# Attention scores with the causal square folded: 192 instead of 256 score columns per two heads

## What was changed

In a causal square of 128 queries and 128 keys the first 64 queries (early) see the first 64 keys only. The change splits each head's score tile into a late part (64 queries, 128 keys) and an early part (64 queries, 64 keys). Two heads share a bank: the late parts of both stand in columns 0 to 127, one on each half of the partitions, and the early parts in columns 128 to 191. So a bank has 192 columns where it had 256. The mask product writes 128 columns a bank (64 to 191). The scores of a slot are 16 matmuls in the program with stationary tiles 64 wide, where there were 8 with tiles 128 wide. The maxima of a step are two reductions and not one (2 x 128 and 2 x 64 columns); the exponentials of a step are two of 128 columns and two of 64, where there were four of 128. Step one of the transposes has two transposes, step two has four: two late ones, and two of early parts of two banks together. VectorE copies the late parts (256 columns a step) and the early parts of the even banks (256 columns, 64 partitions, once a slot); ScalarE copies the early parts of the odd banks from partitions 64 to 127 to partitions 0 to 63, once a slot, after VectorE's last late copy. The attend product keeps its count and size and reads two pieces of 64 columns, of which the upper keys of the early half are zeros set once. The values of a pair are reordered by one more GpSimd copy, so that the order of the tokens is the same everywhere; ScalarE's copies of the key projection become four of 128 columns, where they were two of 256, and the copies of queries, of normalised rows and of the output write other patterns.

```diff
             def exps(k):
                 act.wait_ge(sm["max_done"], k + 1)
                 if k >= 4:
-                    act.wait_ge(sm["pt_done"], k - 3)
+                    act.wait_ge(sm["pt_done"], 2 * (k // 2) - 2)
                 for u in range(2):
-                    for s in range(2):
-                        ins = nc.scalar.activation(prob[:, k % 4, u, s, :],
-                                                   s_banks[:, 2 * (k % 2) + u, s * P:(s + 1) * P],
-                                                   ACT.Exp, bias=negm[:, k % 4, u, s:s + 1])
+                    g = 2 * (k % 2) + u
+                    nc.scalar.activation(p_late[:, k // 2 % 2, g, :], s_banks[:, g, 0:P],
+                                         ACT.Exp, bias=negm[:, k % 4, 0, u:u + 1])
+                    ins = nc.scalar.activation(p_early[:, k // 2 % 2, g, :], s_banks[:, g, P:P + HP],
+                                               ACT.Exp, bias=negm[:, k % 4, 1, u:u + 1])
                 ins.then_inc(sm["exp_done"], 1)
+
+            def copy_early_odd(q):
+                act.wait_ge(sm["pt_copied"], 2 * q + 2)
+                nc.scalar.copy(probT[0:HP, q % 2, 1:NG:2, 0, :],
+                               t_bank[HP:P, 2 * P:4 * P].rearrange("p (u s) -> p u s", u=2))\
+                    .then_inc(sm["pe_moved"], 1)
...
                 exps(k + 2)
                 exps(k + 3)
+                copy_early_odd(NW * i)
                 copy_v(i, par)
...
+            def values_apart(p, par):
+                pool.wait_ge(sm["v_stacked"], 16 * 2 * NG * (p + 1))
+                if p > 1:
+                    pool.wait_ge(sm["v_done"], p - 1)
+                nc.gpsimd.tensor_copy(VC[par][:, :, :].rearrange("p m (h j r) -> p m h j r", h=2, j=NJ),
+                                      VS[par][:, :].rearrange("p (j h r m) -> p m h j r", j=NJ, h=2, m=NM))\
+                    .then_inc(sm["v_apart"], 1)
...
             def maxes(k):
                 dve.wait_ge(sm["s_done"], k // 2 + 1)
-                V.tensor_reduce(negm[:, k % 4, :, :],
-                                s_banks[:, 2 * (k % 2):2 * (k % 2) + 2, 0:2 * P].rearrange("p u (s t) -> p u s t", s=2),
+                g = 2 * (k % 2)
+                V.tensor_reduce(negm[:, k % 4, 0, :], s_banks[:, g:g + 2, 0:P],
+                                axis=AX.X, op=ALU.max, negate=True)
+                V.tensor_reduce(negm[:, k % 4, 1, :], s_banks[:, g:g + 2, P:P + HP],
                                 axis=AX.X, op=ALU.max, negate=True).then_inc(sm["max_done"], 1)
 
             def copy_pt(k):
...
-                V.tensor_copy(probT[:, k % 4, :, :, :].rearrange("p u s t -> p (u s t)"), pt_bank(k)[:, :])\
+                g = 2 * (k % 2)
+                V.tensor_copy(probT[:, k // 2 % 2, g:g + 2, 1, :],
+                              t_bank[:, 0:2 * P].rearrange("p (u s) -> p u s", u=2))\
                     .then_inc(sm["pt_copied"], 1)
+
+            def copy_early_even(q):
+                V.tensor_copy(probT[0:HP, q % 2, 0:NG:2, 0, :],
+                              t_bank[0:HP, 2 * P:4 * P].rearrange("p (u s) -> p u s", u=2))\
+                    .then_inc(sm["pe_copied"], 1)
...
                 copy_pt(k + 1)
+                copy_early_even(NW * i)
...
                 for g in range(NG):
-                    T.matmul(s_banks[:, g, 0:2 * P], ident_b[:, :], mask_q[:, :, :].rearrange("p s t -> p (s t)"),
-                             start=True, stop=False)
-                for s in range(2):
-                    n = 2 * w + s
-                    for g in range(NG):
-                        rows = slice(32 * g, 32 * g + HD)
-                        ins = T.matmul(s_banks[:, g, s * P:(s + 1) * P], QC[par][rows, n, :],
-                                       KS[par][rows, :].rearrange("p (j n w) -> p n j w", j=NJ // KC,
-                                                                  n=2 * NM)[:, n],
-                                       start=False, stop=(s == 1))
+                    T.matmul(s_banks[:, g, HP:HP + P], ident_b[:, :], mask_q[:, :, :].rearrange("p s t -> p (s t)"),
+                             start=True, stop=True)
+                keys = KS[par][:, :].rearrange("p (j h n w) -> p n h j w", j=NJ // KC, h=2, n=NN)
+                for late in range(2):
+                    for s in range(2):
+                        n = 2 * w + s
+                        lo = HP * (1 - s if late else s)
+                        for g in range(NG):
+                            rows = slice(32 * g, 32 * g + HD)
+                            if late:
+                                ins = T.matmul(s_banks[lo:lo + HP, g, 0:P], QC[par][rows, 1, n, :],
+                                               keys[rows, n, :], start=False, stop=True, skip_group_check=True)
+                            else:
+                                ins = T.matmul(s_banks[lo:lo + HP, g, P:P + HP], QC[par][rows, 0, n, :],
+                                               keys[rows, n, 0], start=False, stop=True, skip_group_check=True)
                 ins.then_inc(sm["s_done"], 1)
 
             def transpose_probs(k):
                 pe.wait_ge(sm["exp_done"], k + 1)
+                q, half = divmod(k, 2)
                 if k:
-                    pe.wait_ge(sm["pt_copied"], k if pt_bank(k) is t_bank else k - 1)
+                    pe.wait_ge(sm["pt_copied"], k)
+                if q and half == 0:
+                    pe.wait_ge(sm["pe_copied"], q)
+                    pe.wait_ge(sm["pe_moved"], q)
                 for u in range(2):
-                    for s in range(2):
-                        ins = T.transpose(pt_bank(k)[:, (2 * u + s) * P:(2 * u + s + 1) * P],
-                                          prob[:, k % 4, u, s, :], ident_f[:, :])
+                    ins = T.transpose(t_bank[:, u * P:(u + 1) * P], p_late[:, q % 2, 2 * half + u, :],
+                                      ident_f[:, :])
+                if half:
+                    for u in range(2):
+                        ins = T.transpose(early_t(u), p_early[:, q % 2, 2 * u:2 * u + 2, :].rearrange("p u t -> p (u t)"),
+                                          ident_f[:, :])
                 ins.then_inc(sm["pt_done"], 1)
...
             def attend(i, w):
                 pe.wait_ge(sm["pt_copied"], 2 * (NW * i + w) + 2)
+                pe.wait_ge(sm["pe_copied"], NW * i + w + 1)
+                pe.wait_ge(sm["pe_moved"], NW * i + w + 1)
...
                     for g in range(NG):
+                        halves = probT[:, w % 2, g, :, :].rearrange("p e s -> p (e s)").rearrange(
+                            "p (x s) -> p x s", x=4)[:, s:4 - s:3 - 2 * s, :]
                         ins = T.matmul(out_b[32 * g:32 * g + 32, m * P:(m + 1) * P], V1[i % 2][:, m, g, b, :],
-                                       probT[:, (2 * w + g // 2) % 4, g % 2, s, :], start=True, stop=True)
+                                       halves, start=True, stop=True)
```

More of the change, by code:

```diff
@@ L23 @@
 NW = 4
+NN = 2 * NM
+HP = P // 2
+RH = RPH // 2
 def build_program(nc, x, ctx, Wq, bq, Wk, bk, Wv, bv, Wp, bp, w_fc, b_fc, w_proj, b_proj, out):
@@ L45, in build_program @@
         ones_b = sb("ones_b", [65, P], bf16)
-        mask_q = sb("mask_q", [P, 2, P], bf16)
+        mask_q = sb("mask_q", [P, 2, HP], bf16)
         col_i = sb("col_i", [P, P], i32)
         col_f = sb("col_f", [P, P])
-        colt_i = sb("colt_i", [P, P], i32)
-        colt_f = sb("colt_f", [P, P])
+        colt_i = sb("colt_i", [P, HP], i32)
+        colt_f = sb("colt_f", [P, HP])
         row_i = sb("row_i", [P, 1], i32)
@@ L92, in build_program @@
         KS = [sb(f"KS{n}", [P, NJ // KC * P]) for n in range(2)]
-        QC = [sb(f"QC{n}", [P, 2 * NM, P]) for n in range(2)]
+        QC = [sb(f"QC{n}", [P, 2, NN, HP]) for n in range(2)]
         VS = [sb(f"VS{n}", [P, NJ // KC * P // 2]) for n in range(2)]
+        VC = [sb(f"VC{n}", [P, NM, P]) for n in range(2)]
         w_rows = sb("w_rows", [P, 3, KC, E])
@@ L99, in build_program @@
         negm = sb("negm", [P, 4, 2, 2])
-        prob = sb("prob", [P, 4, 2, 2, P])
-        probT = sb("probT", [P, 4, 2, 2, P])
+        p_late = sb("p_late", [P, 2, NG, P])
+        p_early = sb("p_early", [P, 2, NG, HP])
+        probT = sb("probT", [P, 2, NG, 2, P])
         oT = sb("oT", [P, NJ, 2, 4, RPH])
@@ L140, in build_program @@
             bn1 ag1 eps1 pow1 xn_ready tx_done tx_copied tc_done tc_copied
-            proj_done proj_copied q_stacked k_stacked v_stacked q_apart bias_scaled
-            s_done max_done exp_done pt_done pt_copied av_done v_done v_copied
+            proj_done proj_copied q_stacked k_stacked v_stacked q_apart v_apart bias_scaled
+            s_done max_done exp_done zero_set pt_done pt_copied pe_copied pe_moved av_done v_done v_copied
             o_copied o_moved lden_done rden_done newton onrm_done y_done y_copied
@@ L171, in spread @@
             return ap.unsqueeze(2).to_broadcast([P, n, BLK])
```

(61 more changed lines are left out.)

6 lines of the change are left out of this document (3 added, 3 removed).

## What the kernel has to compute

```python
qh = (layernorm(x) @ Wq.T + bq).reshape(B, 16, 128, 16)      # B = 16
kh = (ctx @ Wk.T + bk).reshape(B, 16, 128, 16)
vh = (ctx @ Wv.T + bv).reshape(B, 16, 128, 16)
scores = einsum('bhqd,bhkd->bhqk', qh, kh) / 4
scores = where(triu(ones(128, 128), k=1), -inf, scores)      # causal
o = einsum('bhqk,bhkd->bhqd', softmax(scores), vh).reshape(B, 128, 256)
x = x + o @ Wp.T + bp
h = gelu(blockquant(layernorm(x)) @ blockquant(w_fc).T + b_fc)     # 1024 wide
x = x + blockquant(h) @ blockquant(w_proj).T + b_proj
```

## The kernel as it stood

| what | before |
|---|---|
| median of 3 runs | 271.31 us (271.07 to 271.72) |
| span of the profiled execution | 269.2 us |
| TensorE matmul busy | 229.3 us, 85%, 2256 records |
| VectorE busy | 200.8 us, 75% |
| ScalarE busy | 174.9 us, 65% |
| GpSimd busy | 112.7 us, 42% |
| exponentials | 256, mean 368 ns |
| row maxima | 64, mean 686 ns |
| copies of t_bank | 64, mean 687 ns |
| transposes of probabilities | 256, mean 286 ns |

### Profiler output for the unedited kernel

The page is one execution under the profiler, slowest core; times in us unless marked ns, Lnnn a source line. Parts: engine busy times, 40 slices in busy tenths (PEclk is TensorE's granted clock), DMA queues, the critical chain, the costliest instruction groups (busy, mean ns, idle before and its releaser), DMA issues.

```text
span 269.2 us, 6301 instructions
## 1 busy us (share of the span) xinstructions
PE 229.3 (85%) x2256; PEld 172.3 (64%) x2264; DVE 200.8 (75%) x439; ACT 174.9 (65%) x463; POOL 112.7 (42%) x113
## 2 busy tenths in 40 slices
PE   7877992998999999999999999889749579789963
PEld 7765762776677777777777877667427356456752
DVE  4432473678678979979979776787798999999970
ACT  1344672567967867876876876798835646478962
POOL 2700011003524624633642641441716474569893
PEclk9997997799999999999999999999998979799999
DMA  6681694044334234224225115213031000001111
GB/s 202 170 253 41 198 262 91 2 83 86 69 75 95 71 73 94 72 64 87 49 53 105 43 44 98 61 26 55 2 49 29 19 23 19 33 29 39 42 58 58
DMA packets 37662, 20.35 MB, mean 76 GB/s; under 512 B 12788, under 2 KB 37376, under 8 KB 37632
## 3 DMA queue, kind: packets, MB, share of 16 engines
q1 hardware_dynamic: 34560, 17.14, 27.5%
q10 hardware_dynamic: 3072, 2.82, 3.5%
HBM read 7.35 MB, written 2.10 MB: 35 GB/s over the span
## 4 chain that ended last, share of the span: by engine, by line
PE 48%; DVE 27%; issue 8%; SPq 6%; DMA 5%; POOL 2%; ACT 2%; ACTq 1%; DVEq 0%; POOLq 0%
PE bank L953 13%; PE bank L1015 8%; PE s_banks L1003 7%; DVE hrn L905 7%; DVE h_amax L888 6%; PE s_banks L997 5%; DVE probT L733 5%; PE bank L1057 5%; PE bank L1038 4%; DMA QS<-full 3%; DMA w_rows<-in_L_xattn_Wq 2%; SPq L249 2%; PE bank L929 2%; SPq L242 2%; POOL hq L628 1%
## 5 line engine op out<-in xcount | busy, mean ns | idle before, releaser
L392 ACT ACTIVATE prob<-s_banks,negm 128x128 f32<-128x128 f32 x256 | 72.9, 368 | 38.3 <-DVE negm L725 36.7
L725 DVE TENSOR_REDUCE negm<-s_banks 128x4 f32<-128x512 f32 x64 | 43.8, 686 | 29.4 <-PE s_banks L1003 29.1
L733 DVE COPY probT<-bank 128x512 f32<-128x512 f32 x64 | 43.9, 687 | 10.4 <-PE bank L1015 10.4
L1015 PE MATMUL bank<-ident_f,prob 128*128 128x128 f32 x256 | 41.5, 286 | 7.9 <-DVE probT L733 7.9
L628 POOL TENSOR_TENSOR hq<-hrn,h_mag 128x1024 bf16<-128x1024 f32 x16 | 30.6, 1912 | 24.5 <-DVE hrn L905 24.2
L1015 PEld LDWEIGHTS bank<-ident_f,prob 128*128 128x128 f32 x256 | 28.0, 143 | 16.2 <-issue 12.6
L953 PE MATMUL bank<-cT,wT 128*128 128x256 f32 x128 | 33.2, 406 | 0.0
L525 POOL TENSOR_TENSOR rs<-ve,neg_half 128x2 f32<-128x2 f32 x8 | 6.3, 790 | 56.3 <-DVE ve L678 56.0
L997 PE MATMUL s_banks<-mask_q,ident_b 128*128 128x256 bf16 x128 | 19.9, 280 | 10.0 <-POOL QC L553 5.1
L478 ACT ACTIVATE s_banks<-s_banks 128x512 f32<-128x512 f32 x32 | 18.0, 581 | 15.2 <-PE s_banks L1164 14.6
L953 PEld LDWEIGHTS bank<-cT,wT 128*128 128x128 f32 x128 | 25.1, 206 | 3.2
(11 more groups left out here) (114 smaller groups left out, 409.3 us busy)
## 6 DMA issues: line engine op xcount, KB each, us to landing
oden<-oT SPq DMA_DIRECT2D x64, 64.0 KB, 2.4
KS<-full SPq DMA_DIRECT2D x32, 64.0 KB, 2.3
VS<-full SPq DMA_DIRECT2D x64, 32.0 KB, 2.0
out<-full SPq DMA_DIRECT2D x16, 128.0 KB, 1.7
QS<-full SPq DMA_DIRECT2D x29, 64.0 KB, 2.3
X<-in_x ACTq DMA_DIRECT2D x1, 1536.0 KB, 7.7
cbuf<-in_ctx SPq DMA_DIRECT2D x6, 256.0 KB, 3.0
fc_rows<-in_L_ffn_w_fc SPq DMA_DIRECT2D x1, 1024.0 KB, 5.9
```

The costliest lines, as they stand in the source:

```text
L392: ins = nc.scalar.activation(prob[:, k % 4, u, s, :], s_banks[:, 2 * (k % 2) + u, s * P:(s + 1) * P], ACT.Exp, bias=negm[:, k % 4, u, s:s ...
L725: V.tensor_reduce(negm[:, k % 4, :, :], s_banks[:, 2 * (k % 2):2 * (k % 2) + 2, 0:2 * P].rearrange("p u (s t) -> p u s t", s=2), axis=AX.X ...
L733: V.tensor_copy(probT[:, k % 4, :, :, :].rearrange("p u s t -> p (u s t)"), pt_bank(k)[:, :])\
L1015: ins = T.transpose(pt_bank(k)[:, (2 * u + s) * P:(2 * u + s + 1) * P], prob[:, k % 4, u, s, :], ident_f[:, :])
```

## Timing with the edit

Run time went up by 4.0%.

| | before | after |
|---|---|---|
| median | 271.51 us (271.07 to 272.01, 4 runs) | 282.22 us (281.19 to 283.71, 4 runs) |
| ratio to before | | 1.0398, 95% interval 1.0343 to 1.0453 |
| span of the profiled execution | 269.2 us | 280.4 us |
| mean granted TensorE clock | 0.962 | 0.909 |
| TensorE matmul busy | 229.3 us, 85% | 223.2 us, 80% |

Some executions of these kernels took 1.5% and more above the fastest of the same kernel; the ratios leave those out, and where it matters the ratio of the medians of all runs stands beside them.

What follows compares the result with a forecast made beforehand. The prediction took TensorE to bound the attention: net -0.2 us a slot, -6 us over 32 slots, with about 1 us given back outside them, for 266.5 us, range 260 to 275 us.

Steps and rivals of the forecast that it cites:

- the head's extra work: Outside the slots: together with the longer copies of keys it gives back about 1 us.
- TensorE is the limit, so the sum is its work in a slot times 32 slots: Attention: TensorE, busy 19.18 of 20 us, sets the time; -0.2 us a slot gives -6 us over 32 slots.
- The size of TensorE's work: TensorE in each slot: mask and transposes shrink, the score block grows, net -0.2 us a slot.
- The score block: Scores of a slot, 16 to 32 records: grows by about 0.25 us if the streams set the pace.
- Mask and transposes: TensorE in each slot: half the mask columns remove 0.22 us, six transposes instead of eight about 0.22 us.
- The rival given for the slower side: Score records cost 0.04 us whatever their size: slot 0.2 us longer, about 277 us; slower by over 0.2% had chance 0.28.
- VectorE and ScalarE: Other engines hardly gain: reductions about the same, VectorE copies save perhaps 0.1 us a slot, exponentials' 0.25 offset by ScalarE's copy.

## Afterwards

### Why the prediction was wrong

The forecast was 266.5 us, faster; measured were 282.2 us, 4% slower than the 271.5 us of the kernel before. In the middle of both kernels the sequences are worked on in pairs, each pair in four slots of eight heads.

**The main cause** is a GpSimd instruction that the forecast left out; its only term for added work outside the slots was about 1 us, for longer copies of keys and "the head's extra work". GpSimd executes in order, and its new copy of each pair's values waits for the values' DMA, 3.7 to 5.1 us a pair, ahead of the normalisation of another pair and of the power of the second layer norm. Without the copy (its reordering left out) the changed kernel took 0.993 of the time before, with it 1.040. The same copy, kept whole and only called later in GpSimd's order, where the values have already landed, gave 1.007. So about 3.3 of the 4.7 points between with and without the copy are its place in the order (by the medians of all runs 1.003, 1.014 and 1.039, so 2.6 of 3.7). The rest stays with the copy itself; which way it costs, as one more step ahead of TensorE or by holding up VectorE, was not shown. Added alone to the kernel before, at the same place, the copy cost 2.1%, and TensorE then idled for it in two places, 2.1 us each, with the granted clock at 0.64 and 0.62 behind them.

**How the wait reached TensorE** is not one path. In the trace VectorE waited for the power, with its copy of the transposed probabilities behind it, and TensorE idled 2.4 us. But moving the power ahead of the normalisation gave nothing (1.041). In that kernel's trace the output DMAs start 0.07 us after the late normalisation, and the queries stand behind them in SyncE's order. A second buffer for the outputs, which lets these DMAs start before the normalisation, gave nothing either (1.040), and both together perhaps a point (1.031 with an interval of 1.017 to 1.045). In all three the power and the normalisation still stood behind GpSimd's wait. Only taking the wait out of GpSimd's order helped.

**"TensorE is the limit, so the sum is its work in a slot times 32 slots"** was the step that failed. It was true of the kernel before, which had 19.18 of 20 us busy, but it says nothing of what stands next. Each pair also passes through SyncE: 4 key, 8 output, 4 query and 8 value DMAs, about 0.6 us to issue each, then landing and reordering. Even without the copy of the values, TensorE waited 0.9 to 3.0 us for the queries at the first slot of each pair. Pairs took 20.3 us against 20.9 before, while the four shorter slots are worth about 2.2 us. Issuing the queries ahead of half the output DMAs as well removed these waits and brought the pairs to 19.9 us. The time was then 0.988 of the time before, which its interval (0.978 to 0.998) does not set apart from the 0.993 without this. So even with both delays out of the way some 3 us were gained, where the forecast had 5. In the changed kernel as it is, TensorE idled 8.8 us for the queries and 7.6 us ahead of the second transposes, where the forecast had neither.

**The size of TensorE's work** was mis-sized in one term, on the safe side. The score block was expected to grow by 0.25 us a slot, on the ground that it streams half as many columns again (half of its 0.70 us would be 0.35). From start to start it shrank from 0.66 to 0.52 us, with 32 records where there were 16. Mask and transposes saved what was said, about 0.2 us each: 0.54 to 0.33 us for the mask, 0.49 to 0.28 us for the first transposes. The unstalled slot is 0.4 to 0.6 us shorter and not 0.2 us, so that a slot came out better than forecast by an error in this term and not by the forecast's reasoning. The rival given for the slower side, that a score record costs 0.04 us whatever its size, is refuted: they took 0.52 / 32 = 0.016 us. The time came out slower for a reason that was no rival in the text.

**VectorE and ScalarE** came out near the forecast. Two reductions of 419 and 282 ns replace one of 686 ns. An exponential of 64 columns took 332 ns and one of 128 columns 381 ns, where it was 368 ns, so that the records of a slot add up to 0.09 us less and not to 0.25; ScalarE's whole busy time went from 174.9 to 181.1 us. Its new copy shows as a wait of TensorE's of 0.5 to 1.3 us in some pairs once the other waits are gone, and in no run as the main cost.

**The clock** was left out. After a stretch with 1.09 of 3.40 us busy the granted clock averaged 0.60, and eight matmuls took 3.25 us instead of 1.73. The mean over the kernel fell from 0.962 to 0.909. The Trainium skill, in "TensorE: Matmul & The Clock Gate", section "What's actually happening", says that the throttled state is the default and that activity releases it; by that, a wait can be paid a second time in the work behind it. The trace agrees for this wait, with 1.5 us. But after a wait of 2.41 us in the next pair, with 1.01 of 3.40 us busy, the granted clock stayed at 1.00 and the eight matmuls took 1.74 us, so that the second price is not paid at every wait. What the clock cost in all was not measured apart from the waits.

**The end of the kernel** shows both prices once more. Of the 11.2 us between the two profiled spans, 3.7 us fall in one slot, the third of the last pair: it took 9.3 us where it took 5.6. GpSimd waited 4.40 us for the values there, TensorE idled 1.86 us behind it, and the granted clock was 0.66 over the ten microseconds around and behind that wait.

### What to carry to other kernels

A small operation placed on an engine with time to spare is priced by what it waits for and by what stands behind it in that engine's order, not by its duration: put an operation that waits for a DMA behind work whose inputs are ready. When the busiest engine gets less work, write down the next cycle of the stage, with DMA issues, landings and reorderings, before multiplying the saving by the number of slots; here it left 0.6 us of some 2.2 us a pair. And when one exit of a wait is closed and nothing changes, look for the other exits before dropping the cause.

### What the runs showed of the hardware

Sixteen score matmuls in the program on stationary tiles of 16 x 64 (32 records, half with 128 and half with 64 moving columns) took 0.52 us, and eight on tiles of 16 x 128 with 128 columns (16 records) took 0.66 us, from the first score to the next matmul: more and smaller tiles, with two of them on different halves of the output partitions, were faster although they stream 1.5 times the columns.

A GpSimd copy held up a small VectorE operation on the same memory. From the timelines of the changed kernel:

```profile
114.65 1.04 POOL L584 COPY QC<-QS 128x1024 f32<-128x1024 f32 x1 [1.70 <-DMA QS<-full]
114.85 0.86 DVE L161 TENSOR_SCALAR w_exp<-w_amax 128x16 int32<-128x16 int32 x1
...
138.27 0.17 DVE L161 TENSOR_SCALAR w_exp<-w_amax 128x16 int32<-128x16 int32 x1
```

An operation on 16 columns that took 0.17 us at 138.27 us, with GpSimd idle, took 0.86 us beside the copy, and ended at 115.71 us, when GpSimd's copy did at 115.69. The Trainium skill, in "SBUF — State Buffer", section "SBUF: two separate sides", describes a pair of ports that VectorE in some modes and GpSimd hold exclusively, each for a whole instruction; the trace agrees with that in these rows. In this place it costs 0.7 us; what it costs over the whole kernel was not measured.
